# Gated cross-attention block: half of each head's sum of squares on POOL, and the rest a unit later

## The chip, the cores and the metric

The kernel runs on one core of a Trainium2 chip. The metric is the device time of one execution in microseconds (us); less is better. The engines are named as the profile names them: PE is TensorE, DVE is VectorE, ACT is ScalarE, POOL is GpSimd, SP is SyncE.

## The reference, cut to what matters

The input is 64 sequences of 64 tokens with 128 features. A gated cross-attention comes first, then a gated stack of six layers, each an attention and an MLP. The change is in the attention of these layers:

```python
qkv = x @ Wqkv                       # 16 heads of 64
q, k, v = jnp.split(qkv, 3, -1)      # -> (b, heads, n, 64)
q = l2norm(q) * qs                   # q / max(norm of the 64 elements, 1e-12)
k = l2norm(k) * ksc
q = q * cos * scale + rotate_half(q) * sin * scale
k = k * cos * inv + rotate_half(k) * sin * inv
out = local_attention(q, k, v)       # masked softmax over 64 keys
x = out @ Wo + x
```

## The kernel before, in words

**Tiling.** The 4096 tokens are 32 tiles of 128 (two sequences each), and 8 of the 16 heads are done at a time, so the attention of a layer consists of 64 units (UNITS). A unit holds q and k of 128 tokens and 8 heads: 128 x 1024 numbers, in the two PSUM banks called QB. There is one QB, so the projection of a unit waits until the unit before it has left the banks. The tiles that follow (`sq`, `ssq`, `t1`, `t2`, `qk`) have two buffers each, used in turn (k).

**What happens to a unit.** PE projects q and k (`project`, six matmuls of 512 columns, line 661). ACT squares both halves out of PSUM into `sq` (`squares_q`, `squares_k`, lines 460 and 467). DVE makes four passes over 1024 elements: `rotated` (line 1003) multiplies the head halves, swapped, by the sine table into `t2`; `sum_squares` (line 1029) adds the 64 squares of every head, 128x1024 into 128x16; `direct` (line 1013) multiplies the banks by the cosine table in place; `add_products` (line 1019) adds both into `t1` and so frees the banks. POOL raises the sums to a floor and to the power -1/2 (`inverse_norms`, line 354) and multiplies `t1` by the result into `qk` (`normalise`, line 362). PE transposes `qk` (`transpose_qk`, line 686), ACT copies the result to SBUF, PE makes the scores (line 697), DVE takes the row maximum and subtracts it, ACT exponentiates, PE transposes the probabilities (`transpose_p`, line 677), multiplies them with v, transposes the result and multiplies it with Wo (`heads_out`, line 728), and DVE adds that to x (`residual`, line 1039).

**Order.** Each engine has its own queue, written out by hand. A function `step` per engine (PE line 736, ACT line 485, DVE line 1059) holds what the engine does in step s of the 64, for several units at once: in step s PE transposes the probabilities of unit s and q and k of unit s+1 and projects unit s+4; ACT squares unit s+4 and behind it exponentiates unit s+1; DVE sums the squares of unit s+3, makes the direct product and the sum of products of unit s+3, and at the step's end rotates unit s+4. POOL has no steps: its loop does `inverse_norms` and `normalise` unit by unit (lines 372 to 378). A tile of x is transposed and split only in every second step, so even and odd steps differ. Before the steps, the first units of a layer are brought up in a sequence of their own (DVE from line 1090, ACT from line 509, PE from line 777).

**Waits.** Counting semaphores order the queues: `a_sq_q` and `a_sq_k` count squared units, `a_ssq` summed ones, `a_floor` units whose sums POOL has read, `a_sum` units out of the banks, `a_qk` normalised ones, `a_res` residuals. ACT writes a buffer of squares again when the sum of the unit two before is counted. DVE's `direct` waits for its own `rotated` to complete, since both touch the banks.

Of the kernel before, what the change touches and what calls it, by code (L numbers as in the profile page):

```python
# [7 lines left out]
TILES = BATCH * SEQ // P  # L8
DEPTH, HEADS, DH = 6, 16, 64
# [5 lines left out]
UNITS = 2 * TILES  # L15
# [24 lines left out]
def gated_flamingo_kernel(nc, x, ctx, mask, g_xattn, g_ffn, W_q, b_q, W_k, b_k, W_v, b_v, W_o, b_o,  # L40
# [3 lines left out]
    ALU = mybir.AluOpType  # L44
    ACT = mybir.ActivationFunctionType
    AX = mybir.AxisListType
# [7 lines left out]
    with es:  # L54
# [58 lines left out]
        def S(name):  # L113
            if name not in names:
                names[name] = sem(name)
            return names[name]
# [79 lines left out]
        RB = banks[:, 6:8, :]  # L196
# [7 lines left out]
        def hold(eng, semaphore, value):  # L204


            eng.wait_ge(semaphore, value)
            eng.sem_inc(S("held"), 1)
# [80 lines left out]
        @block.gpsimd  # L289
        def _(pool):  # L290
            pool.memset(neghalf[:, :], -0.5).then_inc(S("p_const"), 1)
            pool.memset(ones[:, :], 1.0).then_inc(S("p_const"), 1)
            pool.memset(v[:, :, :, :, DH:DH + 1], 1.0).then_inc(S("p_const"), 1)
            pool.memset(oT[:, :, :], 0.0).then_inc(S("p_const"), 1)
            for pad in (0, TILES + 1):
                pool.memset(xf[:, pad, :], 0.0).then_inc(S("p_const"), 1)
            pool.memset(fhT[:, len(HJ) - 1, :], 1.0).then_inc(S("h_one"), 1)
            pool.memset(xpT[:, :, :, :], 0.0).then_inc(S("pT_cleared"), 1)
            pool.memset(xv[:, :, :, :, :, :], 0.0).then_inc(S("v_cleared"), 1)
            pool.wait_ge(S("p_const"), 6)  # L300

            def inverse_deviation(rs, var, eps, rstd, t):

                pool.tensor_scalar(rs, var, 1e-5, None, ALU.add).then_inc(S(eps), 1)
                hold(pool, S(eps), t + 1)
                pool.tensor_tensor(rs, rs, neghalf[:, 0:1], ALU.pow).then_inc(S(rstd), 1)

            def rstd_x(t, k):
                hold(pool, S("x_var"), t + 1)
                inverse_deviation(xrs[:, k % 2, :], xmv[:, k % 2, 1:2], "x_eps", "x_rstd", t)  # L310

            def head_by_head(t, k, first=False):

                hold(pool, S("x_q"), t + 1)
                if not first:

                    hold(pool, S("x_s"), t - 1)
                pool.tensor_tensor(xqm[:, k % 2, :, :], xq[:, :].unsqueeze(1).to_broadcast([P, XG, P]),
                                   group[:, :].unsqueeze(2).to_broadcast([P, XG, P]), ALU.mult).then_inc(S("x_qm"), 1)

            def x_step(i, k):
                s = 4 * i + k
                if x_after_first(i, k):
                    rstd_out(s - 1)
                if x_within(i, k, 4):
                    rstd_x(s + 4, k + 4)
                if x_within(i, k, 3):
                    head_by_head(s + 3, k + 3)

            def rstd_out(t):  # L330
                hold(pool, S("x_var2"), t + 1)
                inverse_deviation(xrs2[:, :], xmv2[:, 1:2], "x_eps2", "x_rstd2", t)

            pool.wait_ge(const_loaded, 16 * CONST_DMAS)
            for t in range(4):
                rstd_x(t, t)
                if t:
                    head_by_head(t - 1, t - 1, first=t < 3)
            run_x_steps(pool, x_step)
            rstd_out(TILES - 1)  # L340
            with pool.Fori(0, DEPTH) as l:

                hold(pool, wa_loaded, (l + 1) * 16 * ATTN_DMAS)
                for n in range(2):
                    part = slice(2 * INNER * n, 2 * INNER + INNER * n)
                    pool.tensor_copy(wqkv_hi[:, part], wcur[:, part]).then_inc(S("w_hi"), 1)
                    hold(pool, S("w_hi"), 2 * l + n + 1)
                    pool.tensor_tensor(wqkv_lo[:, part], wcur[:, part], wqkv_hi[:, part].bitcast(fp32),
                                       ALU.subtract).then_inc(S("w_split"), 1)

                pool.wait_ge(S("f_res"), l * GROUPS)
                pool.wait_ge(S("x_out"), TILES)

                def inverse_norms(u, k):
                    n = l * UNITS + u + 1
                    hold(pool, S("a_ssq"), n)
                    pool.tensor_scalar(rinv[:, k, :, :], ssq[:, k, :, :], NORM_FLOOR, None, ALU.max).then_inc(S("a_floor"), 1)  # L357
                    pool.wait_ge(S("a_floor"), n)
                    pool.tensor_tensor(rinv[:, k, :, :], rinv[:, k, :, :],  # L359
                                       neghalf[:, :].rearrange("p (a b) -> p a b", a=2), ALU.pow).then_inc(S("a_rinv"), 1)  # L360

                def normalise(u, k, first=False):
                    n = l * UNITS + u + 1
                    if not first:

                        hold(pool, S("a_trk"), n - 2)
                    hold(pool, S("a_sum"), n)
                    pool.wait_ge(S("a_rinv"), n)
                    pool.tensor_tensor(qk[:, k, :, :, :], t1[:, k, :, :, :],  # L369
                                       rinv[:, k, :, :].unsqueeze(3).to_broadcast([P, 2, HH, DH]), ALU.mult).then_inc(S("a_qk"), 1)  # L370

                for u in range(2):
                    inverse_norms(u, u)
                    normalise(u, u, first=True)
                with pool.Fori(1, TILES) as t:
                    for k in range(2):
                        inverse_norms(2 * t + k, k)
                        normalise(2 * t + k, k)

                hold(pool, wm_loaded, (l + 1) * 16 * MLP_DMAS)  # L380
                pool.tensor_copy(w1_hi[:, :], wcur[:, C_W1:C_W2]).then_inc(S("w1_hi_ready"), 1)
                hold(pool, S("w1_hi_ready"), l + 1)
                pool.tensor_tensor(w1_lo[:, :], wcur[:, C_W1:C_W2], w1_hi[:, :].bitcast(fp32), ALU.subtract).then_inc(S("w1_split"), 1)
                with pool.Fori(0, GROUPS) as g:
                    G = l * GROUPS + g
                    hold(pool, S("f_var"), G + 1)
                    pool.tensor_scalar(fve[:, :], fmv[:, :, 1], 1e-5, None, ALU.add).then_inc(S("f_eps"), 1)
                    pool.wait_ge(S("f_eps"), G + 1)
                    pool.tensor_tensor(frs[:, :], fve[:, :], neghalf[:, 0:GT], ALU.pow).then_inc(S("f_rstd"), 1)

                    hold(pool, S("f_xT"), G + 1)
                    pool.tensor_tensor(fx_lo[:, :], fxT, fx_hi[:, :].bitcast(fp32), ALU.subtract).then_inc(S("f_xlo"), 1)
# [477 lines left out]
        def _(dve):  # L870
# [127 lines left out]
            def split_x(l, t, par):  # L998

                dve.wait_ge(S("a_xhi"), l * TILES + t + 1)  # L1000
                dve.tensor_tensor(xs_lo[:, par, :], TB[:, 0, 0:XW], xs_hi[:, par, :].bitcast(fp32), ALU.subtract).then_inc(S("a_xlo"), 1)  # L1001
# [27 lines left out]
            def sum_squares(l, u, k, first=False):  # L1029

                n = l * UNITS + u + 1
                if not first:

                    dve.wait_ge(S("a_floor"), n - 2)
                dve.wait_ge(S("a_sq_q"), n)
                dve.wait_ge(S("a_sq_k"), n)
                dve.tensor_reduce(ssq[:, k, :, :], sq[:, k, :, :, :], AX.X, ALU.add).then_inc(S("a_ssq"), 1)  # L1037

            def residual(l, u, t):
                dve.wait_ge(S("a_y"), l * OUTS + u + 1)  # L1040
# [17 lines left out]

            def step(l, i, k):
                s, n = 4 * i + k, l * UNITS + 4 * i + k + 1  # L1060
                if within(i, k, 3):
                    sum_squares(l, s + 3, (k + 3) % 2)
                if within(i, k, 3):
                    direct(l, s + 3)
                residual(l, s, 2 * i + (k - 1) // 2)
# [15 lines left out]
            with dve.Fori(0, DEPTH) as l:  # L1081
# [6 lines left out]
                dve.wait_ge(S("tab_ready"), l + 1)  # L1088
                dve.wait_ge(S("f_res"), l * GROUPS)
                split_x(l, 0, 0)  # L1090
                sum_squares(l, 0, 0, first=True)
                rotated(l, 0, 0)
                direct(l, 0)
                add_products(l, 0, 0, first=True)
                split_x(l, 1, 1)
                sum_squares(l, 1, 1, first=True)
                rotated(l, 1, 1, src=RB)
                direct(l, 1, src=RB)
                add_products(l, 1, 1, first=True, src=RB)
                sum_squares(l, 2, 0)  # L1100
                rotated(l, 2, 0)
                direct(l, 2)
                add_products(l, 2, 0)
# [101 lines left out]
def within(i, k, ahead):  # L1205

    return not isinstance(i, int) or 4 * i + k + ahead < UNITS
# [55 lines left out]
```

## Time and profile before

The kernel took 3775.24 us, the median of 3 runs (3772.39 to 3777.84).

| | before |
|---|---|
| profiled execution, its own time | 3777.93 us |
| its span, first to last instruction | 3775.6 us |
| mean granted PE clock | 0.962 of full speed |
| PE busy | 3438.1 us (91%) |
| DVE busy | 3247.9 us (86%) |
| POOL busy | 2271.1 us (60%) |
| ACT busy | 2026.9 us (54%) |
| DVE's sum of squares, 384 times | 464.2 us, 1209 ns each |

A busy share is an average over the cross-attention at the start, six attention stages and six MLP stages. Busy times of instructions that follow each other on an engine overlap a little, so what an instruction holds its engine for is read from one start to the next. Matmul ends are modelled.

### The profile page before, as it was taken

To read this page: it belongs to the slowest core of one execution; us is meant where nothing else is said; L and a number is where in the kernel's file an instruction comes from. 1 tells how busy PE (TensorE), PEld (TensorE's weight loads), DVE (VectorE), ACT (ScalarE), POOL (GpSimd) and SP (SyncE) were. 2 spreads that over 40 slices of the span, in tenths; PEclk is the share of its full clock that TensorE was granted. 3 is DMA by queue.
4 is the path that set the end of the run, shared out by engine and by line. 5 is a ranking of instruction groups with operands and counts; after the bars stand their busy time and mean duration, and the time that the engine had idled before them with its cause. 6 is when DMAs were issued, how large, how long until landed. Compare 5 with 4: busy or idle time off the path is not lost.

```text
span 3775.6 us, 118356 instructions
## 1 busy us (share of the span) xinstructions
PE 3438.1 (91%) x46324; PEld 2804.6 (74%) x46324; DVE 3247.9 (86%) x4952; ACT 2026.9 (54%) x3948; POOL 2271.1 (60%) x1505
## 2 busy tenths in 40 slices
PE   4776999998899998899998899998999998999998
PEld 3555777777777777777777777777777777777776
DVE  4787999995999995999995999995999985999985
ACT  2333566653566653566653566653566653566653
POOL 2333766663766663766663766663766663766662
PEclk9787999999999999999998999999999999999998
DMA  1001000001000001000001000000000001000000
GB/s 42 8 6 33 1 0 0 0 0 30 1 0 0 0 0 30 1 0 0 0 0 30 1 0 0 0 0 30 1 0 0 0 0 30 1 0 0 0 0 23
DMA packets 41695, 25.21 MB, mean 7 GB/s; under 512 B 18316, under 2 KB 40080, under 8 KB 40848
## 3 DMA queue, kind: packets, MB, share of 16 engines
q1 hardware_dynamic: 41616, 23.99, 2.2%
q8 instruction: 70, 1.15, 0.1%
q14 instruction: 9, 0.07, 0.0%
HBM read 21.88 MB, written 2.10 MB: 6 GB/s over the span
## 4 chain that ended last, share of the span: by engine, by line
PE 51%; DVE 20%; issue 15%; ACT 11%; DVEq 1%; POOL 1%; SPq 0%; DMA 0%; ACTq 0%; POOLq 0%
PE banks L561 41%; DVE t L1026 6%; DVE banks L1017 5%; ACT sq L469 5%; PE banks L693 5%; PE banks L682 3%; ACT prob L473 3%; DVE ssq L1037 1%; ACT sq L465 1%; PE banks L615 1%; DVE x_l L933 1%; DVE x_nm L920 1%; DVE t L1011 1%; DVE xf L1043 1%; PE banks L806 1%
## 5 line engine op out<-in xcount | busy, mean ns | idle before, releaser
L359 POOL TENSOR_TENSOR rinv<-rinv,neghalf 128x16 f32<-128x16 f32 x384 | 1123.9, 2927 | 32.1
L465 ACT ACTIVATE sq<-banks 128x512 f32<-128x512 f32 x384 | 230.3, 600 | 973.1 <-PE banks L561 973.1
L369 POOL TENSOR_TENSOR qk<-t,rinv 128x1024 f32<-128x1024 f32 x384 | 732.1, 1907 | 31.9 <-DVE t L1026 2.2
L561 PE MATMUL banks<-wqkv_hi,xs_hi 128*128 128x512 f32 (+1 forms) x1536 | 598.4, 390 | 65.1 <-DVE t L1026 40.0
L357 POOL TENSOR_SCALAR rinv<-ssq 128x16 f32<-128x16 f32 x384 | 96.3, 251 | 794.2 <-DVE ssq L1037 794.2
L1011 DVE TENSOR_TENSOR t<-banks,tab 128x1024 f32<-128x1024 f32 x384 | 470.2, 1224 | 92.4 <-ACT sq L469 68.1
L561 PE MATMUL banks<-wqkv_hi,xs_lo 128*128 128x512 f32 (+1 forms) x1536 | 526.0, 342 | 0.0
L561 PE MATMUL banks<-wqkv_lo,xs_hi 128*128 128x512 f32 (+1 forms) x1536 | 525.8, 342 | 0.0
L1037 DVE TENSOR_REDUCE ssq<-sq 128x16 f32<-128x1024 f32 x384 | 464.2, 1209 | 19.2 <-ACT sq L469 19.2
L1026 DVE TENSOR_TENSOR t<-banks,t 128x1024 f32<-128x1024 f32 x384 | 470.5, 1225 | 1.0
L1017 DVE TENSOR_TENSOR banks<-banks,tab 128x1024 f32<-128x1024 f32 x384 | 469.9, 1224 | 0.6
L693 PE MATMUL banks<-ident,qk 128*128 128x128 f32 x3072 | 440.4, 281 | 1.3 <-ACT v L483 1.3
L478 ACT ACTIVATE qkT<-banks 128x512 f32<-128x512 f32 x768 | 423.8, 618 | 3.4 <-PE banks L693 3.3
L561 PE MATMUL banks<-wcur,oT 128*128 128x128 f32 x3120 | 419.7, 278 | 4.1 <-ACT oT L502 4.1
L561 PEld LDWEIGHTS banks<-wcur,oT 128*128 128x128 f32 x3120 | 385.5, 194 | 6.6 <-ACT oT L502 6.4
L561 PEld LDWEIGHTS banks<-wqkv_hi,xs_hi 128*128 128x128 f32 x1536 | 293.5, 191 | 128.9 <-DVE t L1026 73.2
L693 PEld LDWEIGHTS banks<-ident,qk 128*128 128x128 f32 x3072 | 344.5, 142 | 46.3 <-ACT v L483 2.7
L561 PEld LDWEIGHTS banks<-wqkv_hi,xs_lo 128*128 128x128 f32 x1536 | 293.0, 191 | 36.8 <-DVE xs_lo L1001 0.7
L561 PEld LDWEIGHTS banks<-wqkv_lo,xs_hi 128*128 128x128 f32 x1536 | 295.2, 192 | 18.5
L682 PE MATMUL banks<-ident,prob 128*128 128x128 f32 x1536 | 255.2, 289 | 53.9 <-ACT prob L473 41.1
L473 ACT ACTIVATE prob<-prob 128x512 f32<-128x512 f32 x384 | 241.1, 628 | 74.8 <-DVE prob L1056 74.4
L561 PEld LDWEIGHTS banks<-v,probT 64*64 64x64 f32 x12288 | 215.5, 134 | 86.9 <-issue 63.1
(124 smaller groups left out, 6496.7 us busy)
## 6 DMA issues: line engine op xcount, KB each, us to landing
wcur<-in_L_ffn_Wqkv_dram SPq DMA_DIRECT2D x6, 1536.0 KB, 6.4
wcur<-in_L_ffn_Wo_dram SPq DMA_DIRECT2D x6, 512.0 KB, 7.3
xr<-in_x_dram SPq DMA_DIRECT2D x4, 512.0 KB, 6.5
ctxs<-in_ctx_dram SPq DMA_DIRECT2D x32, 64.0 KB, 1.7
out_dram<-xr SPq DMA_DIRECT2D x8, 256.0 KB, 2.4
wcur<-in_L_ffn_W_dram SPq DMA_DIRECT2D x6, 341.0 KB
wcur<-in_L_ffn_W_dram SPq DMA_DIRECT2D x6, 128.0 KB
wcur<-in_L_ffn_b_dram SPq DMA_DIRECT2D x30, 0.5 KB
```

What stands on the lines that cost most here:

```text
L359: pool.tensor_tensor(rinv[:, k, :, :], rinv[:, k, :, :], neghalf[:, :].rearrange("p (a b) -> p a b", a=2), ALU.pow).then_inc(S("a_rinv"), 1)
L369: pool.tensor_tensor(qk[:, k, :, :, :], t1[:, k, :, :, :], rinv[:, k, :, :].unsqueeze(3).to_broadcast([P, 2, HH, DH]), ALU.mult).then_inc( ...
L465: act.activation(sq[:, k, 0, :, :], src[:, 0, :].rearrange("p (h d) -> p h d", d=DH), ACT.Square).then_inc(S("a_sq_q"), 1)
L473: act.activation(prob[:, :, :, :], prob[:, :, :, :], ACT.Exp).then_inc(S("a_exp"), 1)
L478: act.activation(qkT[:, a, :, :], TB[:, a, :].rearrange("p (r q) -> p r q", q=P), ACT.Copy).then_inc(S("a_qT" if a == 0 else "a_kT"), 1)
L561: return pe.matmul(dst, a, b, start=start, stop=stop, skip_group_check=True)
L682: m = pe.transpose(RB[:, 1, P * r:P * r + P], prob[:, r, :, :].rearrange("p h k -> p (h k)"), ident[:, :])
L693: m = pe.transpose(TB[:, a, P * r:P * r + P], qk[:, k, a, 2 * r:2 * r + 2, :].rearrange("p h d -> p (h d)"), ident[:, :])
L1011: dve.tensor_tensor(dst, pair[:, :, ::-1, :], by, ALU.mult).then_inc(S("a_prod"), 1)
L1017: dve.tensor_tensor(whole, whole, tab[:, 0:2, :, :].rearrange("p a h d -> p (a h d)"), ALU.mult).then_inc(S("a_direct"), 1)
L1026: dve.tensor_tensor(t1[:, k, :, :, :].rearrange("p a h d -> p (a h d)"), src.rearrange("p a n -> p (a n)"), t2[:, k, :, :, :].rearrange("p ...
L1037: dve.tensor_reduce(ssq[:, k, :, :], sq[:, k, :, :, :], AX.X, ALU.add).then_inc(S("a_ssq"), 1)
```

## The change: what it does

POOL gets a function `fold_squares`: for each unit it adds the upper 32 squares of every head to the lower 32, in place, 128x512 elements. Its queue becomes: fold of unit u+1, then floor, power and normalising of unit u; the last two units stand behind the loop. DVE's `sum_squares` adds 32 elements a head instead of 64 (128x512 elements), waits for the fold (`a_fold`) instead of for the squares, and in step s takes unit s+2 instead of unit s+3. In the sequence ahead of the steps, DVE's sum comes behind `rotated` instead of ahead of it, and the sum of unit 2 moves into the first step. `hold` is a wait followed by a count on a semaphore that nobody waits for.

```diff
+                def fold_squares(u, k):
+                    hold(pool, S("a_sq_k"), l * UNITS + u + 1)
+                    pool.tensor_tensor(sq[:, k, :, :, 0:DH // 2], sq[:, k, :, :, 0:DH // 2], sq[:, k, :, :, DH // 2:DH],
+                                       ALU.add).then_inc(S("a_fold"), 1)
...
+                fold_squares(0, 0)
                 for u in range(2):
+                    fold_squares(u + 1, (u + 1) % 2)
                     inverse_norms(u, u)
                     normalise(u, u, first=True)
-                with pool.Fori(1, TILES) as t:
+                with pool.Fori(1, TILES - 1) as t:
                     for k in range(2):
+                        fold_squares(2 * t + k + 1, (k + 1) % 2)
                         inverse_norms(2 * t + k, k)
                         normalise(2 * t + k, k)
+                for k in range(2):
+                    if k == 0:
+                        fold_squares(UNITS - 1, 1)
+                    inverse_norms(UNITS - 2 + k, k)
+                    normalise(UNITS - 2 + k, k)
...
                     dve.wait_ge(S("a_floor"), n - 2)
-                dve.wait_ge(S("a_sq_q"), n)
-                dve.wait_ge(S("a_sq_k"), n)
-                dve.tensor_reduce(ssq[:, k, :, :], sq[:, k, :, :, :], AX.X, ALU.add).then_inc(S("a_ssq"), 1)
+                dve.wait_ge(S("a_fold"), n)
+                dve.tensor_reduce(ssq[:, k, :, :], sq[:, k, :, :, 0:DH // 2], AX.X, ALU.add).then_inc(S("a_ssq"), 1)
...
-                if within(i, k, 3):
-                    sum_squares(l, s + 3, (k + 3) % 2)
+                if within(i, k, 2):
+                    sum_squares(l, s + 2, k % 2)
...
                 split_x(l, 0, 0)
+                rotated(l, 0, 0)
                 sum_squares(l, 0, 0, first=True)
-                rotated(l, 0, 0)
                 direct(l, 0)
                 add_products(l, 0, 0, first=True)
                 split_x(l, 1, 1)
+                rotated(l, 1, 1, src=RB)
                 sum_squares(l, 1, 1, first=True)
-                rotated(l, 1, 1, src=RB)
                 direct(l, 1, src=RB)
                 add_products(l, 1, 1, first=True, src=RB)
-                sum_squares(l, 2, 0)
                 rotated(l, 2, 0)
```

## Rows read from the trace of the kernel before

**Rows 1.** Waits, 1540 to 1960 us: who for whom, us, times, longest.

```profile
PEld banks L682 <- ACT prob L473: 18.8, 58, 0.4
```

**Rows 2.** Chain that ended last: start us, us, what.

```profile
1703.70 4.56 PE banks L561 x84
...
1713.86 1.69 PE banks L561 x6
```

**Rows 3.** Timeline of PE: start us, us, engine, line, operation, idle before.

```profile
1702.07 0.66 PE L682 MATMUL banks<-ident,prob 128*128 128x128 f32 x4
...
1703.54 1.06 PE L561 MATMUL banks<-wcur,oT 128*128 128x128 f32 x8
1704.52 0.38 PE L561 MATMUL banks<-identw,xc 128*64 128x192 f32 x1
...
1705.00 0.70 PE L561 MATMUL banks<-v,probT 64*64 64x65 f32 x32
...
1706.57 0.50 PE L561 MATMUL banks<-wqkv_hi,xs_hi 128*128 128x512 f32 x1
...
1709.56 0.66 PE L682 MATMUL banks<-ident,prob 128*128 128x128 f32 x4 [0.17 <-ACT prob L473]
...
1711.03 1.06 PE L561 MATMUL banks<-wcur,oT 128*128 128x128 f32 x8
...
1716.73 0.66 PE L682 MATMUL banks<-ident,prob 128*128 128x128 f32 x4
```

**Rows 4.** Timeline of DVE.

```profile
1708.15 0.69 DVE L1056 TENSOR_TENSOR prob<-banks,negmax 128x512 f32<-128x512 f32 x1
1708.98 1.23 DVE L1011 TENSOR_TENSOR t<-banks,tab 128x1024 f32<-128x1024 f32 x1
1710.12 1.21 DVE L1037 TENSOR_REDUCE ssq<-sq 128x16 f32<-128x1024 f32 x1
1711.25 1.22 DVE L1017 TENSOR_TENSOR banks<-banks,tab 128x1024 f32<-128x1024 f32 x1
1712.38 0.28 DVE L1043 TENSOR_TENSOR xf<-xf,banks 128x128 f32 x1
1712.58 1.23 DVE L1026 TENSOR_TENSOR t<-banks,t 128x1024 f32<-128x1024 f32 x1
```

**Rows 5.** Timeline of ACT.

```profile
1700.89 0.60 ACT L469 ACTIVATE sq<-banks 128x512 f32<-128x512 f32 x1
1701.39 0.62 ACT L473 ACTIVATE prob<-prob 128x512 f32<-128x512 f32 x1
...
1708.87 0.63 ACT L473 ACTIVATE prob<-prob 128x512 f32<-128x512 f32 x1
```

**Rows 6.** Timeline of POOL.

```profile
1704.14 0.25 POOL L357 TENSOR_SCALAR rinv<-ssq 128x16 f32<-128x16 f32 x1 [2.03 <-DVE ssq L1037]
...
1707.48 1.91 POOL L369 TENSOR_TENSOR qk<-t,rinv 128x1024 f32<-128x1024 f32 x1
```

**Rows 7.** Groups by line, shapes apart: count, busy us, mean ns, idle before.

```profile
L392 POOL TENSOR_TENSOR fx_lo<-x_qm,fx_hi 128x512 fp32r<-128x512 f32 x48 | 60.9, 1268 | 229.1 <-ACT x_qm L532 229.1
L369 POOL TENSOR_TENSOR qk<-t,rinv 128x1024 f32<-128x1024 f32 x384 | 732.1, 1907 | 31.9 <-DVE t L1026 2.2
...
L1050 DVE TENSOR_REDUCE negmax<-banks 128x8 f32<-128x512 f32 x384 | 261.6, 681 | 2.3 <-PE banks L561 2.2
```

**Rows 8.** Timeline at the start of a layer, DVE and POOL.

```profile
1499.82 2.29 DVE L1086 TENSOR_TENSOR tab<-rot,wcur 128x2048 f32<-128x2048 f32 x1
...
1500.11 4.23 POOL L348 TENSOR_TENSOR wqkv_lo<-wcur,wqkv_hi 128x1024 fp32r<-128x1024 f32 x1 [0.18 <-POOL wqkv_hi L346]
```

**Rows 9.** Timeline of the same layer's first units.

```profile
1507.12 1.22 DVE L1037 TENSOR_REDUCE ssq<-sq 128x16 f32<-128x1024 f32 x1 [3.33 <-ACT sq L469]
...
1509.29 0.60 ACT L469 ACTIVATE sq<-banks 128x512 f32<-128x512 f32 x1
...
1521.96 0.80 PE L561 MATMUL banks<-wqkv_hi,xs_hi 128*128 128x512 f32 x1 [4.65 <-DVE t L1026]
```

## The prediction

> **What bounds the kernel now.** I read the page first (all four compute engines well filled, the chain of waits mixed from TensorE, VectorE and ScalarE), then the waits inside one attention stage, then the chain in order of time, then the timeline of each engine through two neighbouring units. An attention stage is 64 units; units come in pairs, since every second one also transposes a new tile of x. The PE transposes of the probabilities start at 1702.07, 1709.56 and 1716.73 [rows 3]: 7.49 us for the even unit (with the x transpose), 7.17 us for the odd one, 14.66 us a pair.
>
> No single engine sets this. In the even unit the chain runs through PE without a break up to the end of the projections of q and k (1703.70 + 4.56 = 1708.26) [rows 2], then through ACT's squares and exponentials to the next transposes. In the odd unit the projection starts only at 1713.86 and ends at 1715.55 [rows 2], because it waits for VectorE's sum of products, which begins at 1712.58 and takes 1.23 us [rows 4]. In every unit PE also waits for the exponentials, 58 times in 420 us, 18.8 us in all, 0.32 us each [rows 1].
>
> So three rings lie close together. Ring V: projection, squares, the four VectorE passes, projection: 1.69 + 0.02 + 0.60 + 0.10 on PE and ACT, then 1713.81 - 1708.98 = 4.83 on VectorE, 0.05 back: 7.29. Ring E: the transposes, everything PE has up to the projection, the squares of k, the exponentials, the next transposes; VectorE is not in it as long as the row maximum is subtracted in time. And POOL's own loop, with about 2 us of slack now: it starts a unit at 1704.14, after 2.03 us of idle time, and ends it at 1709.39 (1707.48 + 1.91), 5.25 us [rows 6].
>
> **The change part by part.**
>
> VectorE's sum. It is now 1.21 us busy and holds the engine 1.13 us (1710.12 to 1711.25) [rows 4]. No row has a reduction of 128x512 from SBUF; the one of 128x512 from PSUM takes 681 ns [rows 7]. With the same 0.08 us of overlap it holds 0.60 us, so VectorE saves 0.53 us a unit. Bounds: 0.61 if it scales exactly in half, 0 if halves read with gaps cost like whole rows; I take 0.53, the nearest row. Ring V becomes 6.76 us. The pass after the sum waits for the rotated product, which ends at 1708.98 + 1.23; the short sum still covers that.
>
> POOL's fold. The trace has no POOL addition of 128x512 with gaps. Nearest is the subtraction of 128x512 from two full inputs, 1268 ns; an operation of 128x1024 whose second input is broadcast takes 1907 ns, so half of that, 0.95, is the low end and 1907 the high end, for the gaps between runs of 32 elements [rows 7]. I take 1.27: same size, two full inputs. POOL's loop then lasts 5.25 + 1.27 + two gaps of about 0.08 = 6.67 us, under any period I expect. It is queued ahead of the small operations of the older unit, and runs beside VectorE's rotated product and sum: with E the end of the squares of k, the fold runs from E+0.2 (VectorE starts its rotated product at E+0.10, 1708.26 + 0.02 + 0.60 to 1708.98 [rows 2, 4]; I allow POOL twice that) to E+1.5. POOL's next step begins at 1704.14 now, E+2.65 with E = 1700.89 + 0.60 = 1701.49 [rows 5, 6]; the sum that releases it is 0.53 shorter, so E+2.12. The fold costs nothing there; it would start to delay that step from 1.8 us on. The new wait of VectorE on the fold is for a fold made a unit earlier, so it never binds in the steady part.
>
> A page of the Trainium skill speaks against the move: "GPSIMD Engine Reference", section "Engine selection", sends element-wise work to VectorE since GpSimd needs about twice as long on two inputs. The rows agree on the price (1.27 us bought for 0.53 us saved); by that rule the exchange loses 0.74 us a unit if POOL were on the path.
>
> The unit's delay. The normalised q and k of a unit are finished a unit later than now: at E+2.12+5.25 = E+7.37, and PE wants them at the next unit's transposes, E+T+1.07 with T the period (the transposes of p at 1702.07 are E+0.58, and some 0.5 us of them come first). With T = 6.94 that is E+8.01, so 0.6 us of slack remain where there were over 7, a whole unit more. The buffers of squares are freed long before ScalarE writes them again: VectorE's sum ends near E+1.9, and the next unit's squares come after the projection that begins at 1706.57, E+5.08 [rows 3].
>
> What is late next, even unit. Nothing of PE moves before 1708.26. The exponentials start at 1708.87, 0.61 after the projection's end, because VectorE's subtraction runs to 1708.15 + 0.69 = 1708.84 [rows 4, 5]; where it is early, they start 0.50 after the squares of k do (1700.89 to 1701.39) [rows 5]. With VectorE early: 0.11 gained, 7.38.
>
> Odd unit. Without the wait for VectorE, PE needs the even unit's 1708.26 - 1702.07 = 6.19 less the x transpose, 1705.00 - 1704.52 = 0.48: 5.71 to the projection's end [rows 2, 3]. Another ring then bites: the residual waits for PE's output product, which begins at 1711.03 and takes 1.06 [rows 3]; 0.05 for the semaphore, 0.20 until the sum of products follows, 1.23 for it, 0.05 back: 2.60 after 1711.03. PE itself is there after 1706.57 - 1703.54 - 0.48 = 2.55. So 0.05 is lost, and the odd unit is 5.71 + 0.05 + 1.18 (1715.55 to 1716.73) = 6.94: 0.23 gained.
>
> The stage's start. The projection of unit 3 waits 4.65 us for the third sum of products, ending about 1521.91 [rows 9]. With the new order: rotated product at 1507.12 instead of the sum; the fold of unit 0 ends at about 1507.02 + 0.2 + 1.27 = 1508.5, so the sum goes from 1508.6, the direct product from 1509.2, the sum of products from 1510.45, the split from 1511.6, rotated 1511.85, sum 1513.0 (its fold, after 1509.89, is done at 1511.4), direct 1513.6, sum of products 1514.85, then unit 2 without a sum of squares: 1516.0, 1517.25, 1518.5, end 1519.75. That is 2.1 us earlier. POOL allows it just so: fold 1 to 1511.4, unit 0 to 1516.7, fold 2 to 1518.05, unit 1 to 1523.4, where PE would transpose it about 3.5 us after the projection's start. I take 2.1, with 0 to 3 as bounds.
>
> The sum. A stage has 29 even units at 0.11 (3.2), 32 counted like odd ones (30 odd, the first and the last with a sum) at 0.23 (7.4), and 2.1 at the start: 12.7 us; six stages, 76 us. The profiled execution took 3777.9 us, so 3702; the median of the runs lies 2.7 lower: 3699.
>
> **The rivals.**
>
> A, PE alone sets the pace. Then its waits for the exponentials go too, 0.2 us a unit more, near 80 us in all: about 3620. For it: PE's 0.32 us per unit [rows 1]. Against: the exponentials stand behind the squares of k in ScalarE's queue, and the change doesn't move them.
>
> B, the fold costs about 1.9 us. POOL's loop is then 1.91 + 5.40 = 7.31 against 7.33 today, the steady gain is gone and the start keeps under 1 us: some 10 to 20 us of gain, 3757 to 3765, and no change from 1.95 us on. For it: 16 runs of 32 elements twice in and once out, which no POOL row has.
>
> C, slower: POOL becomes the engine that sets the period. The point is a fold of 1.95 us; each 0.1 us above costs 360 units x 0.1 = 36 us. Place: fold, floor, power, normalise in one queue. The price could come from VectorE blocking POOL: at the start of a stage POOL's subtraction of 128x1024 took 4.23 us, begun inside VectorE's 2.29 us table product, though 1268 ns for 512 elements make some 2.5 for 1024 [rows 7, 8]. Were the fold held until the rotated product ends, it would cost 1.27 + 1.14 = 2.41, the period 7.81, and the kernel 360 x 0.48 = 173 us more: 3948. Against it: the normalising operation runs beside VectorE's subtraction and rotated product now (1707.48 to 1709.39 in the even unit) and its mean over 384 is the 1907 ns of each shown one [rows 4, 6, 7]; the table product reads two SBUF tiles, the attention's passes one. The Trainium skill says the same ("SBUF — State Buffer", "Who interferes with whom"): a VectorE instruction with two SBUF inputs contends with a GpSimd one that reads SBUF, one with a single SBUF input does not, and a reduction never does on this chip. The rows agree.
>
> D, it doesn't do what it says: the short sum holds VectorE nearly as long as the long one. Then only the start gains, about 3765.
>
> **How the numbers follow.** Forecast 0.70 (3675 to 3725). A 0.06. B and D together 0.14, of which 0.09 faster and 0.05 no change (within 0.2%, 7.5 us, about what can be told from none). C 0.10, of which 0.01 ends within 0.2%. So faster 0.85, no change 0.06, slower 0.09. The range runs from halfway to A, 3645, to the end of B, 3770; A's low part and C stay outside.
>
> **What would show it.** VectorE's sum at about 0.68 us; POOL's fold at about 1.27 and its idle time before the floor shrunk from 2 us to under 1; the pair of units at 14.3 us instead of 14.66; waits of PE for the sum of products nearly gone, those for the exponentials still 0.2 us or more a unit; residual waiting for the output product; the third sum of products 2 us earlier in each stage. Wrong: a fold of over 1.8 us, PE waiting for normalised q and k before their transposes, or a pair of units as long as now.

## The result and the profile after

The changed kernel takes 3713.55 us (median of 4, 3708.03 to 3716.95) against 3773.81 (median of 4): a ratio of 0.9835, 95% interval 0.9821 to 0.9849, 60 us less. The profiled execution took 3708.03 us at a span of 3706.2, PE's granted clock 0.965 (0.962 before).

The two instructions of the exchange, grouped by line (count, busy us, mean ns, idle before and who ended it):

```profile
L356 POOL TENSOR_TENSOR sq<-sq 128x512 f32<-128x512 f32 x384 | 491.8, 1281 | 57.7 <-ACT sq L482 55.8 <-DVE ssq L1049 1.6
L362 POOL TENSOR_SCALAR rinv<-ssq 128x16 f32<-128x16 f32 x384 | 95.8, 249 | 223.2 <-DVE ssq L1049 222.7
...
L1049 DVE TENSOR_REDUCE ssq<-sq 128x16 f32<-128x512 f32 x384 | 259.4, 675 | 1.0 <-POOL sq L356 1.0
```

The fold costs 1.28 us (1.27 forecast, from the subtraction in [rows 7]), VectorE's sum 0.675 instead of 1.209. The sum waits for the fold 1.0 us in the whole kernel. POOL's idle time ahead of the floor is 0.58 us a unit on average (223.2 / 384); it was 2.03 in the unit of [rows 6].

PE's transposes of the probabilities, even unit first (start, us, engine, line):

```profile
1511.06 0.65 PE L695 MATMUL banks<-ident,prob 128*128 128x128 f32 x4
...
1518.45 0.66 PE L695 MATMUL banks<-ident,prob 128*128 128x128 f32 x4
...
1525.49 0.66 PE L695 MATMUL banks<-ident,prob 128*128 128x128 f32 x4
```

The even unit lasts 7.39 us, the odd one 7.04; before they were 7.49 and 7.17 [rows 3]. Waits, 1600 to 1900 us (us, times, longest; PEld is PE's load of a matmul's weights):

```profile
PEld banks L695 <- ACT prob L486: 10.9, 41, 0.3
DVE xf L1055 <- PE banks L574: 6.1, 31, 0.2
PEld banks L574 <- DVE t L1039: 4.2, 21, 0.2
```

PE still waits for the exponentials, 0.27 us in each unit (0.32 before [rows 1]). New is VectorE waiting for PE's output product with its residual. PE still waits 0.2 us for the sum of products, once a pair: that wait has not gone. The chain in order of time shows why, through one odd unit (start, us, what):

```profile
1706.56 0.97 PE banks L706 x8
1707.54 0.91 PE banks L574 x8
1708.45 0.03 issue
1708.47 0.07 DVEq L1055
1708.55 0.05 issue
1708.60 0.07 DVE xf L1055
1708.67 0.05 issue
1708.71 0.02 DVEq L1038
1708.73 0.07 issue
1708.80 1.23 DVE t L1039
1710.03 0.04 issue
1710.07 1.68 PE banks L574 x6
```

The output product ends at 1708.45, VectorE's queue runs a register instruction for the residual (DVEq, 0.07; the residual's address depends on the loop's count), the residual starts at 1708.60, the sum of products at 1708.80, and PE projects at 1710.07.

**Where the time went.** From the first stage's table product to the last pass of VectorE, the six layers take 3404.7 us before and 3340.1 after, 64.6 less; the span is 69.4 shorter, and the other 4.8 lie ahead of the first stage (365.51 against 360.71), where nothing was changed. In the other profiles of this study that stage starts anywhere from 359.36 to 365.42, so the 4.8 are no gain, and the two profiled executions differ by more (70 us) than the medians (60). One stage, measured between starts of VectorE's rotated product:

| | before | after | gain a stage |
|---|---|---|---|
| units 4 to 62, 29 pairs | 425.33, 14.667 a pair | 418.28, 14.423 a pair | 7.05 |
| unit 62 to 63 | 7.29 | 7.03 | 0.26 |
| unit 0 to 4 (third layer) | 24.72 | 23.17 | 1.55 |

To the last row comes that the first rotated product no longer stands behind a sum (1.14 us). So a stage gains about 10 us, of which 2.7 at its start; six stages make 60, as the medians do, and the rest of the 64.6 lies outside these units.

### The profile page after: what moved, and what is told of

Read it like the earlier page. It is cut to its first block, busy times and chain, and to the rows that moved or that the text cites. A ratio compares the mean times of both kernels' runs of the same rounds, so it can differ in the third digit from the quotient of the medians.

```text
span 3706.2 us, 119370 instructions
## 1 busy us (share of the span) xinstructions
PE 3417.7 (92%) x46324; PEld 2798.4 (76%) x46324; DVE 3076.3 (83%) x4952; ACT 2005.4 (54%) x3948; POOL 2753.6 (74%) x1889
## 4 chain that ended last, share of the span: by engine, by line
PE 66%; DVE 13%; ACT 12%; issue 6%; POOL 1%; DVEq 1%; SPq 0%; DMA 0%; ACTq 0%; POOLq 0%
PE banks L574 48%; PE banks L706 10%; PE banks L695 7%; DVE t L1039 6%; ACT prob L486 6%; ACT sq L482 5%; PE banks L628 1%; DVE x_l L946 1%; DVE x_nm L933 1%; PE banks L819 1%; DVE xf L1055 0%; DVE x_v L923 0%; DVEq L1055 0%; PE banks L651 0%; DVE banks L1030 0%
## 5 line engine op out<-in xcount | busy, mean ns | idle before, releaser
L374 POOL TENSOR_TENSOR qk<-t,rinv 128x1024 f32<-128x1024 f32 x384 | 731.8, 1906 | 30.1
L356 POOL TENSOR_TENSOR sq<-sq 128x512 f32<-128x512 f32 x384 | 491.8, 1281 | 57.7 <-ACT sq L482 55.8
L574 PEld LDWEIGHTS banks<-qkT 64*64 64x64 f32 x12288 | 216.7, 135 | 84.8 <-issue 84.8
L574 PE MATMUL banks<-v,probT 64*64 64x65 f32 x12288 | 268.5, 224 | 12.5 <-ACT probT L501 12.5
```

The costliest lines, as they stand in the source:

```text
L356: pool.tensor_tensor(sq[:, k, :, :, 0:DH // 2], sq[:, k, :, :, 0:DH // 2], sq[:, k, :, :, DH // 2:DH], ALU.add).then_inc(S("a_fold"), 1)
L374: pool.tensor_tensor(qk[:, k, :, :, :], t1[:, k, :, :, :], rinv[:, k, :, :].unsqueeze(3).to_broadcast([P, 2, HH, DH]), ALU.mult).then_inc( ...
L574: return pe.matmul(dst, a, b, start=start, stop=stop, skip_group_check=True)
```

## The experiments

A pair below is 1/29 of the time from the rotated product of unit 4 to that of unit 62. Times are medians, ratios to the kernel before with 95% intervals. Edits are shown against the changed kernel and in part (`...`).

**What makes the gain: the shorter sum or the new order?**

`e1`, the order alone: the fold is left out and the sum is whole again.

```diff
-                fold_squares(0, 0)
...
-                dve.wait_ge(S("a_fold"), n)
-                dve.tensor_reduce(ssq[:, k, :, :], sq[:, k, :, :, 0:DH // 2], AX.X, ALU.add).then_inc(S("a_ssq"), 1)
+                dve.wait_ge(S("a_sq_q"), n)
+                dve.wait_ge(S("a_sq_k"), n)
+                dve.tensor_reduce(ssq[:, k, :, :], sq[:, k, :, :, :], AX.X, ALU.add).then_inc(S("a_ssq"), 1)
```

> The changed kernel's order (rotated product first, sum of squares a unit later) with the full sum of 1024 on VectorE and no fold on POOL. Theory (the steady gain comes from the 0.53 us that VectorE is spared in each unit, the later order only makes room for POOL): pair of units as before, 14.67 us; only the start of a stage is shorter, by the sum of unit 2 that is no longer ahead of the third sum of products, about 1.1 us in each of six stages: 3767 us, between 3760 and 3773. Rival (the order brings the gain, the size of the sum is indifferent): pair 14.42 us and about 3714 us.

Measured: 3766.28 us, 0.9976 (0.9966 to 0.9987), pair 14.665. By itself the order leaves the pair as it was, so the steady gain needs the shorter sum; the order brings some 9 us (5 to 13 by the interval), at the stages' starts. No run has the shorter sum in its old place without the fold.

`e3`, the half sum without the fold: the upper half of the squares stays out of the norms.

```diff
-                fold_squares(0, 0)
...
-                dve.wait_ge(S("a_fold"), n)
+                dve.wait_ge(S("a_sq_q"), n)
+                dve.wait_ge(S("a_sq_k"), n)
```

> The changed kernel without the fold: VectorE sums the lower 32 squares of each head alone, so the upper half of the squares is left out of the norms. Theory (POOL's fold is off the path and disturbs nothing): steady pair 14.42 us as with the fold, at most 1 us less at the start of each stage, 3705 to 3715 us. Rival (the fold takes from VectorE or ScalarE by sharing memory ports, or holds POOL's results back): pair below 14.3 us and under 3695 us.

Measured: 3712.76 us, 0.9834 (0.9817 to 0.9850), pair 14.42. Without its 492 us of folding on POOL the kernel is no faster and the pair is the same: in the steady units the fold is covered whole and takes nothing from the other engines. Only at a stage's start does it show: units 0 to 4 of the third layer take 22.67 us here and 23.17 with the fold, some 2 us over the six stages, too little for the medians.

**How much room has POOL, and what is the delay for?**

`e2`, the fold and the half sum in the unit's old place.

```diff
-                        fold_squares(2 * t + k + 1, (k + 1) % 2)
+                        fold_squares(2 * t + k, k)
                         inverse_norms(2 * t + k, k)
...
-                if within(i, k, 2):
-                    sum_squares(l, s + 2, k % 2)
+                if within(i, k, 3):
+                    sum_squares(l, s + 3, (k + 3) % 2)
...
```

> The fold on POOL and the half sum on VectorE, but for the same unit as before the change: POOL folds a unit, waits for VectorE's sum of it, and goes on with floor, power and normalising. Theory: POOL's loop becomes a single chain, fold 1.28, 0.17 to VectorE, sum 0.68, 0.15 back, 5.25 for the rest, 0.08 to the next fold = 7.6 us, longer than today's 7.21 and than the 7.33 of before: (7.62 - 7.33) x 384 = some 110 us slower than before, 3880 us, between 3850 and 3920. Rival (the delay of a unit is not needed, since POOL has slack): within 10 us of the changed kernel, 3714 us.

Measured: 3857.34 us, 1.0216 (1.0199 to 1.0233), pair 14.98, 7.49 a unit where 7.62 was expected. Waits, 1600 to 1900 us:

```profile
POOL rinv L362 <- DVE ssq L1043: 40.4, 40, 1.1
DVE ssq L1043 <- POOL sq L356: 24.5, 40, 0.7
```

In each unit VectorE waits 0.6 us for the fold and POOL 1.0 us for the sum: each waits for the other. The same exchange gains 60 us where fold and sum lie a unit apart, and loses 82 us (3857.3 against 3775.7 of the kernel before in these runs) where one follows the other. The unit of delay is what makes the fold free.

`e4` and `e5`, an idle addition behind each fold, of 128x128 (N = 1) in `e4` and of 128x512 (N = 4) in `e5`; nothing reads its result.

```diff
                     pool.tensor_tensor(sq[:, k, :, :, 0:DH // 2], ...
...
+                    pool.tensor_tensor(idle[:, 4 * k:4 * k + N, :], wx[:, 0:N, :], wx[:, 4 - N:4, :], ALU.add)
```

> The changed kernel with an idle addition of 128x128 on POOL behind each fold, about 0.44 us and a gap of 0.08, so that POOL's loop is 5.40 + 1.28 + 0.52 = 7.20 us. Theory (POOL has about half a microsecond of slack a unit and nothing waits for it): the period of 7.21 us just holds, the starts of the stages lose up to 1 us each: 3713 to 3730 us. Rival (POOL is on the path already): 384 x 0.52 = 200 us more than the changed kernel, some 3910 us.

Measured: 3713.84 us, 0.9839 (0.9822 to 0.9855), pair 14.42. Another 0.47 us on POOL costs nothing.

> The changed kernel with an idle addition of 128x512 on POOL behind each fold: POOL's loop is 5.40 + 1.28 + 0.08 + 1.27 = 8.03 us. Theory (past the slack POOL sets the period): a unit takes 8.03 instead of 7.21 us, 370 units x 0.82 = 303 us and up to 3 us for each start: 4015 to 4045 us. Rival (POOL works ahead, or its additions overlap): well under that, below 3950 us.

Measured: 3810.27 us, 1.0087 (1.0071 to 1.0104), pair 14.89. My time was wrong and lies in the rival's range, but the mechanism holds. POOL's timeline, one unit:

```profile
1706.22 1.29 POOL L357 TENSOR_TENSOR sq<-sq 128x512 f32<-128x512 f32 x1
1707.47 1.04 POOL L359 TENSOR_TENSOR idle<-wx 128x512 f32<-128x512 f32 x1
1708.47 0.26 POOL L364 TENSOR_SCALAR rinv<-ssq 128x16 f32<-128x16 f32 x1
1708.81 2.92 POOL L366 TENSOR_TENSOR rinv<-rinv,neghalf 128x16 f32<-128x16 f32 x1
1711.81 1.91 POOL L376 TENSOR_TENSOR qk<-t,rinv 128x1024 f32<-128x1024 f32 x1
1713.68 1.27 POOL L357 TENSOR_TENSOR sq<-sq 128x512 f32<-128x512 f32 x1
```

POOL waits for nobody any more, its loop is 1713.68 - 1706.22 = 7.46 us, and that is the period (14.89 / 2). The addition cost 1.0 us where I had put 1.27 and a gap, and the rest of the loop is 6.46 where I had 6.68, so it came to 7.46, not 8.03. Without it the changed kernel's loop is 6.46 of 7.21 us: 0.75 us of slack.

**What limits the odd unit now?**

`e6`: PE's output product ahead of the transposes of q and k.

```diff
+                heads_out(n - 1, (k + 1) % 2)
                 if within(i, k, 1):
                     transpose_qk(n + 1, (k + 1) % 2, n + 1)
-                heads_out(n - 1, (k + 1) % 2)
```

> In PE's step the output product (oT with Wo) stands ahead of the transposes of q and k instead of behind them, so that the residual can start some 0.9 us earlier. Theory (in odd units the path is output product, residual, sum of products, projection, which took 2.69 us from the product's start where I had counted 2.60, against 2.55 that PE itself needs): odd unit from 7.03 to 6.89 us, even unit unchanged at 7.39, pair 14.28 us, 180 pairs x 0.14 = 25 us less than the changed kernel: 3688 us, between 3680 and 3700. Rival (PE and the exponentials alone set both units): pair 14.42 us, 3714 us.

Measured: 3769.87 us, 0.9984 (0.9975 to 0.9994), pair 14.75: 56 us slower than the changed kernel, outside what either theory gave. PE's timeline, even unit and odd unit:

```profile
1710.03 0.66 PE L695 MATMUL banks<-ident,prob 128*128 128x128 f32 x4
...
1712.93 0.37 PE L574 MATMUL banks<-identw,xc 128*64 128x192 f32 x1 [0.38 <-ACT qkT L491]
...
1717.86 0.66 PE L695 MATMUL banks<-ident,prob 128*128 128x128 f32 x4
...
1724.76 0.66 PE L695 MATMUL banks<-ident,prob 128*128 128x128 f32 x4
```

The odd unit did what was expected, 6.90 us. The even one went to 7.83: its x transpose writes the bank of the transposed q and waits until ScalarE has copied that, 0.38 us. The output product had been the work that hid this copy.

`e9`: the same in odd units alone.

```diff
+                if k % 2:
+                    heads_out(n - 1, (k + 1) % 2)
                 if within(i, k, 1):
                     transpose_qk(n + 1, (k + 1) % 2, n + 1)
-                heads_out(n - 1, (k + 1) % 2)
+                if k % 2 == 0:
+                    heads_out(n - 1, (k + 1) % 2)
```

> The changed kernel with the output product ahead of the transposes of q and k in the odd units alone, where PE has no x transpose. Theory (the odd unit hangs on output product, residual, sum of products; in the even units the product covers the evacuation of the transposed q, for which the x transpose waits, so it must stay behind there): odd unit 6.91 us as with the product ahead in all units, even unit 7.39 as in the changed kernel, pair 14.30: 180 x 0.12 = 22 us less than the changed kernel, 3692 us, between 3685 and 3702. Rival (the loss in the even units came from the odd units' order): pair 14.42 or more, 3714 us or slower.

Measured: 3688.58 us, 0.9763 (0.9747 to 0.9779), pair 14.29. PE's wait for the sum of products is gone from the waits (4.2 us from 1600 to 1900 us in the changed kernel, none listed for `e9`), and the product and the transposes together take as long as in the old order (1.96 us), so the gain is the residual's path: it was a limit of the odd unit.

**What limits both units now?**

`e7`: the exponentials in halves.

```diff
-                act.activation(prob[:, :, :, :], prob[:, :, :, :], ACT.Exp).then_inc(S("a_exp"), 1)
+                for r in (0, PAIRS // 2):
+                    part = prob[:, r:r + PAIRS // 2, :, :]
+                    act.activation(part, part, ACT.Exp).then_inc(S("a_exp"), 1)
...
-                pe.wait_ge(S("a_exp"), n)
+                pe.wait_ge(S("a_exp"), 2 * n - 1)
...
+                    if r == PAIRS // 2:
+                        pe.wait_ge(S("a_exp"), 2 * n)
```

> The changed kernel with ScalarE's exponentials in two instructions of 128x256, PE's first two transposes of the probabilities waiting for the first alone. Theory (the even unit is set by the ring projection, squares of k, exponentials, transposes, in which PE waits 0.25 us a unit; the ring of the odd unit goes through them too): each unit about 0.2 us shorter, then PE's own work sets the pace: pair 13.95 to 14.05 us instead of 14.42, 180 x 0.42 = 76 us less than the changed kernel: 3638 us, between 3625 and 3665. Rival (PE alone sets the even unit): pair at 14.42 us, 3714 us.

Measured: 3746.50 us, 0.9920 (0.9904 to 0.9937), pair 14.61: slower than the changed kernel by 33 us, outside what either theory gave. Waits, 1600 to 1900 us:

```profile
DVE t L1028 <- ACT sq L482: 15.1, 41, 0.5
...
PEld banks L710 <- ACT v L498: 13.8, 41, 0.3
DVE xf L1059 <- PE banks L576: 10.5, 41, 0.3
```

The wait for the exponentials is no longer in the list, and in its place PE waits, a few matmuls later, for ScalarE's copy of v before it transposes k. That copy stands behind the exponentials and the output's copy in ScalarE's queue, and two exponentials take 0.09 us more than one (0.71 against 0.62).

`e8`, the edits of `e6` and `e7` together.

> The exponentials in halves and the output product ahead of the transposes of q and k together. Theory: the residual's path goes too, and PE alone sets the pace, 13.9 us a pair: 3620 to 3640 us, 5 to 20 us under the exponentials in halves alone. Rival (each of the two gains is the same gain): the same time as the better of the two alone.

Measured: 3799.29 us, 1.0064 (1.0048 to 1.0081), pair 14.92: the two losses add up.

`e12`: the copy of v ahead of the output's copy, exponentials whole.

```diff
+                if within(i, k, 2):
+                    evac_v(n + 2, k)
                 act.wait_ge(S("a_otr"), n)
                 act.activation(oT[:, :, :], ...
-                if within(i, k, 2):
-                    evac_v(n + 2, k)
```

> The changed kernel with ScalarE's copy of v ahead of its copy of the output and the exponentials whole. Theory (PE waits for the exponentials before it waits for v): pair 14.42 us, 3708 to 3719 us. Rival (the copy of v alone held PE): pair near 14.14 us, 3664 us.

Measured: 3675.93 us, 0.9735 (0.9719 to 0.9751), pair 14.23. Wrong: I expected nothing. The wait for v was there all along, 0.1 us in each unit, with no row of its own. Transposes of q and k and the output product behind them, first in the changed kernel, then in `e12`:

```profile
1706.40 1.14 PE L706 MATMUL banks<-ident,qk 128*128 128x128 f32 x8
1707.38 1.06 PE L574 MATMUL banks<-wcur,oT 128*128 128x128 f32 x8
```

```profile
1708.47 1.04 PE L706 MATMUL banks<-ident,qk 128*128 128x128 f32 x8
1709.35 1.06 PE L574 MATMUL banks<-wcur,oT 128*128 128x128 f32 x8
```

From the transposes' start to the product's it is 0.98 us in the one and 0.88 in the other, for the same eight matmuls. A merged row (x8) hides the wait in its middle: single instructions of the changed kernel show the copy of v ending at 1706.83 and the first transpose of k starting at 1706.88.

`e10`: both edits, halves and v first, on the changed kernel; `e11`: both on the kernel before.

> The exponentials in halves, and ScalarE's copy of v ahead of its copy of the transposed output. Theory (two rings through ScalarE lie side by side, squares of k, exponentials, transposes of p, and squares of k, exponentials, output copy, copy of v, transposes of k; the halves shortened the first and lengthened the second by 0.09): with v ahead the second is 0.48 us shorter, the even unit 7.2, the odd one 6.9, pair 14.14: 180 x 0.28 = 50 us less than the changed kernel, 3664 us, between 3645 and 3680. Rival (the halves lose since ScalarE's second instruction delays everything behind it): no faster than the changed kernel, 3714 us or more.

Measured: 3632.43 us, 0.9622 (0.9605 to 0.9638), pair 13.98. 81 us less than the changed kernel, more than the 50 expected (the 0.1 us for v had been taken for PE's work), and the fastest version of this study.

> The same two edits of ScalarE on the kernel before. Theory (before the change the ring through VectorE's four passes is 7.29 us a unit, close under the period, and these edits leave it as it is): pair at least 14.55 instead of 14.67, at most 20 us less than before, 3754 to 3776 us. Rival (VectorE's passes were not a limit before either, and the same 50 us are to be had): 3725 us.

Measured: 3769.53 us, 0.9979 (0.9970 to 0.9989), pair 14.64. Against the ring through VectorE's four passes, 7.29 us, ScalarE's edits gain next to nothing: the edits that bring 81 us after the change bring 6 before it. That VectorE's passes were the limit before rests on this pair of runs. They are not gone for good. In `e10`'s chain all four stand again, once a pair, ahead of the odd unit's projection:

```profile
1702.47 0.61 ACT sq L482
...
1703.18 0.06 DVE t L1028
...
1704.32 0.24 DVE ssq L1053
...
1704.91 1.15 DVE banks L1034
...
1706.31 1.23 DVE t L1043
1707.54 0.04 issue
1707.58 1.68 PE banks L576 x6
```

From the even unit's projection (its end at 1702.45) to the start of the odd one it is 5.13 us through ScalarE's squares and VectorE; the other 8.85 us of the pair are PE without a break, up to 1716.43. In the changed kernel's chain, above, only the last of the four passes stood there. How to shorten what is left was not tried.

## Why the prediction was right, and where it was not

- **The prices.** Fold 1.28 us (1.27 forecast), sum 0.675 us (0.68). Held, and so did the cover: in the steady units POOL's fold costs nothing (`e3`), with a loop of 6.93 us POOL still costs nothing (`e4`: 6.46 + 0.47), and with 7.46 it is the period (`e5`). The slack was 0.75 us, where 7.21 - 6.67 = 0.54 follows from my loop: the gaps of 0.08 that I put around the fold are not there.
- **VectorE is spared 0.53 us a unit, 0.12 arrive.** The forecast's frame, three rings side by side, held: with ring V out of the way the other rings allow only a part of what VectorE was spared. The pair gained 0.24 us (14.667 to 14.423) of 1.06; 0.34 were forecast.
- **Even unit:** 7.38 forecast, 7.39 measured. The step held: the exponentials start 0.49 us after the squares of k do, where before it was 0.59 or 0.60.
- **Odd unit, the step that failed in size:** 6.94 forecast, 7.04 measured. The ring through the output product, the residual and the sum of products was named, but its term "0.05 for the semaphore" is 0.16: from the product's start to the residual's it was 1.22 us (1707.38 to 1708.60), not 1.11. The difference is the 0.07 us of the queue's register instruction and the issue around it; before, that instruction ran from 1712.12 to 1712.20, inside the direct product (1711.25 + 1.22 in [rows 4]), and cost nothing. 30 units x 6 stages x 0.1 = 18 us, about the difference between the 76 us forecast and the 60 measured. `e9` shows the worth of the whole path by taking it away: 25 us. So one sign failed: PE's waits for the sum of products, said to be nearly gone, are 4.2 us from 1600 to 1900 us, and were 5.2 there before.
- **"PE needs 5.71":** that held 0.1 us of waiting for v, taken for work (`e12`). It did not touch the forecast, since the wait stayed, but it made three expectations wrong (`e7`, `e10`, `e12`).
- **The start of a stage:** 2.1 us forecast for the third sum of products. In the third layer it was 2.2: from the end of the first squares of k, the projection of unit 3 starts after 12.76 us (1480.15 to 1492.91); before, after 14.9 (the 1507.12 and 1521.96 of [rows 9], the sum starting 0.1 after the squares). PE waits 0.56 there instead of 4.65. That POOL allows it "just so" is seen too: PE waits 2.06 us for the first normalised unit, a wait that was not forecast here and that "What would show it" had named as a sign of being wrong. It comes once a stage and in no steady unit, and behind it PE still waits 0.56 us for VectorE.

```profile
1489.29 1.10 PE L706 MATMUL banks<-ident,qk 128*128 128x128 f32 x8 [2.06 <-POOL qk L374]
...
1492.91 0.80 PE L574 MATMUL banks<-wqkv_hi,xs_hi 128*128 128x512 f32 x1 [0.56 <-DVE t L1039]
```

- **The rivals.** A (PE alone) fell: PE still waits. (Halfway from 3699 to A's 3620 is 3660; the 3645 of the range lies lower, and nothing hung on it.) B and C turn on a fold of 1.9 us; it costs 1.28, and `e5` shows that C's mechanism is real with more work on POOL. VectorE and POOL did not block each other, as [rows 4, 6] let expect: normalising takes 1906 ns after as before. The rule of the Trainium skill ("SBUF — State Buffer", "Who interferes with whom") agrees with that. D fell with the 675 ns.

## What to carry to other kernels

Where engines pass a unit around in several rings of nearly the same length, work taken off one engine is worth only the distance to the next ring; find that ring before adding up the saving, and edit it next (here 60 us for the first ring, 81 us more for the second, and only 6 for the second alone). Then look at the chain again: the first ring can come back, as it did in `e10`. POOL took the work for nothing because it was moved to a unit whose result nobody waited for yet and POOL's loop stayed under the period; the same work in the same unit cost 82 us. Before an instruction is moved ahead, look at which copy it had been hiding (`e6`).

## What was not expected of the hardware

- POOL's addition of 128x512 took 1.04 us in `e5`, where both inputs are the same elements, and 1.28 in the fold with two different ones, written in place; no run shows which of the two differences counts. The fold's runs of 32 elements took 1.28 us, whole rows in the subtraction 1.27.
- The residual on VectorE, waited for, starts 0.15 us after the product's end: 0.03 issue, 0.07 for the queue's register instruction, 0.05 issue.
